# A convolutional attention's projection in plain fp32, and its probabilities turned over 113 rows

**Trace summary.** The page is one execution under the profiler, slowest core; times in us unless marked ns, Lnnn a source line. Parts: engine busy times, 40 slices in busy tenths (PEclk is TensorE's granted clock), DMA queues, the critical chain, the costliest instruction groups (busy, mean ns, idle before and its releaser), DMA issues. The chain is left out here.

```text
span 271.4 us, 6799 instructions; the slowest of 8 cores (270.5 to 271.4 us)
## 1 busy us (share of the span) xinstructions
PE 246.0 (91%) x2278; PEld 202.7 (75%) x2278; DVE 191.7 (71%) x511; ACT 203.7 (75%) x538; POOL 189.3 (70%) x200
## 2 busy tenths in 40 slices
...
GB/s 129 159 260 235 1 123 196 2 120 2 0 30 93 1 62 0 2 4 0 123 57 2 2 4 1 98 80 0 58 64 1 0 2 58 21 2 27 32 2 63
DMA packets 12877, 14.38 MB, mean 53 GB/s; under 512 B 1786, under 2 KB 11976, under 8 KB 12844
## 3 DMA queue, kind: packets, MB, share of 16 engines
...
## 5 line engine op out<-in xcount | busy, mean ns | idle before, releaser
L1081 PE MATMUL ring_ps<-w,h 128*128 128x256 f32 x192 | 45.3, 379 | 0.0
L2044 POOL TENSOR_TENSOR acc<-acc,tmp 128x256 f32<-128x256 f32 x48 | 35.0, 730 | 7.5 <-issue 1.8
L1081 PEld LDWEIGHTS ring_ps<-w,h 128*128 128x128 f32 x192 | 36.4, 190 | 5.1
L1977 POOL TENSOR_TENSOR logit<-logit,lmax 128x784 f32<-128x784 f32 x16 | 25.3, 1586 | 10.0 <-DVE lmax L1633 10.0
L1984 POOL TENSOR_TENSOR prob<-prob,rden 128x784 f32<-128x784 f32 x16 | 27.8, 1741 | 6.4 <-DVE rden L1642 6.4
L1889 POOL TENSOR_TENSOR z_r<-z_ss,minus_half 128x2 f32<-128x2 f32 (+1 forms) x25 | 17.4, 696 | 19.3 <-ACT z_sq_out L1397 19.2
L1397 ACT ACTIVATE z_sq_out<-ring_ps,root_eps 128x256 bf16<-128x256 f32 x48 | 22.3, 473 | 10.9 <-PE ring_ps L1081 10.0
L844 PE MATMUL ring_ps<-xn,wqkv 128*128 128x392 f32 (+2 forms) x80 | 27.1, 489 | 1.9 <-DVE xn L1612 1.9
L1855 DVE TENSOR_TENSOR z_s<-z_r,g_w 128x2 f32<-128x2 f32 x24 | 7.9, 328 | 27.9 <-POOL z_r L1889 22.4
L1340 ACT ACTIVATE h_sq_out<-ring_ps,root_eps 128x256 bf16<-128x256 f32 x48 | 22.6, 486 | 4.2 <-PE ring_ps L773 3.7
L1889 POOL TENSOR_TENSOR h_r<-h_ss,minus_half 128x2 f32<-128x2 f32 (+1 forms) x25 | 17.4, 698 | 8.9 <-ACT h_sq_out L1340 8.9
...
## 6 DMA issues: line engine op xcount, KB each, us to landing
...
```

The lines of the kernel that those rows point to most:

```text
L1081: mm = pe.matmul(to[:, e * C:(e + 1) * C], h[:, row, tok], w2[:, row, :], start=False, stop=(e == 1 and c == CC - 1))
L1977: pool.tensor_tensor(logit[:, p % 2, :, :], logit[:, p % 2, :, :], lmax[:, p % 2, :].unsqueeze(2).to_broadcast([P, HEADS, N]), ALU.subtrac ...
L2044: pool.tensor_tensor(mine, mine, tmp[:, n % SLOTS, :], ALU.add).then_inc(combined.sem, 1)
```

**Timings so far.**

| what | value |
|---|---|
| time, median of 3 runs | 273.85 us (273.14 to 273.87) |
| span of the profiled execution, slowest core | 271.4 us |
| spans of the eight cores | 270.5 to 271.4 us |
| TensorE (PE) busy | 246.0 us, 91% of the span |
| ScalarE (ACT) busy | 203.7 us, 75% |
| VectorE (DVE) busy | 191.7 us, 71% |
| GpSimd (POOL) busy | 189.3 us, 70% |
| `prob_t`, the copies of the turned probabilities, 128x512 | 32 on ScalarE, 608 ns each, 17.6 us |

**Reference program.**

```python
def conv_attention(x):                       # x: images, 49, 256
    q, k, v = split_heads(group_norm(x) @ qkv_w.T + qkv_b)     # 16 heads of 16
    attn = softmax(q * 16 ** -0.5 @ k.T + position_bias)       # 49 x 49 a head
    out = merge_heads(attn @ v)
    return out @ proj_w.T + proj_b

x = x + conv_attention(x)
t = x + causal_attention(layer_norm(x))      # 49 tokens an image
y = t + experts(layer_norm(t))               # top 2 of 4, two layers each
```

**Change tried.** The projection becomes two plain fp32 matmuls a pair. With it go the halves of its weights and of the attention's output: one copy on ScalarE (`o_out`) stands where a copy and a subtraction stood. The raw weights get a buffer of their own, `proj_w`. The transposes of the probabilities take rows 0 to 112 (`QROWS` = 113), so that each gives 113 columns instead of 128, and the copies behind them are narrower. In the schedule the names that fall away are taken out and `out_hi` becomes `o_out`; the order of all others is the same.

```diff
+QROWS = HALF + N
...
-        proj_hi = sb("proj_hi", [P, CC, C], F32R)
-        proj_lo = sb("proj_lo", [P, CC, C], F32R)
+        proj_w = sb("proj_w", [P, CC, C])
...
-        prob_t = sb("prob_t", [P, 2, HEADS // 2, P])
+        prob_t = sb("prob_t", [P, 2, HEADS // 2, QROWS])
...
-        o_h = sb("o_h", [P, 2, CC, PT], F32R)
-        o_l = sb("o_l", [P, 2, CC, PT], F32R)
+        o = sb("o", [P, 2, CC, PT])
...
-            "attend": lambda i: (o_l_ready, i + 1),
+            "attend": lambda i: (o_ready, i + 1),
...
-                        mm = pe.transpose(to[:, j * P:(j + 1) * P],
-                                          prob[:, p % 2, heads, :].rearrange("p h n -> p (h n)"), ident[:, :])
+                        mm = pe.transpose(to[:, j * QROWS:(j + 1) * QROWS],
+                                          prob[0:QROWS, p % 2, heads, :].rearrange("p h n -> p (h n)"), ident[0:QROWS, 0:QROWS])
...
-                    pe.wait_ge(o_l_ready.sem, o_l_ready.at(s, p + 1))
+                    pe.wait_ge(o_ready.sem, o_ready.at(s, p + 1))
                     if s.block("B") == 0:
-                        pe.wait_ge(proj_split.sem, proj_split.at(SETUP, 1))
-                    split_product(to[0:PT, 0:C], lambda c: o_h[:, p % 2, c, :], lambda c: o_l[:, p % 2, c, :],
-                                  lambda c: proj_hi[:, c, :], lambda c: proj_lo[:, c, :]).then_inc(projected.sem, 1)
+                        pe.wait_ge(proj_loaded, LOADED[proj_loaded])
+                    for c in range(CC):
+                        mm = pe.matmul(to[0:PT, 0:C], o[:, p % 2, c, :], proj_w[:, c, :], start=(c == 0), stop=(c == CC - 1))
+                    mm.then_inc(projected.sem, 1)
...
-                def proj_hi_out(s, _):
-
-                    act.wait_ge(proj_loaded, LOADED[proj_loaded])
-                    act.activation(proj_hi[:, :, :], raw_proj, ACT.Copy).then_inc(proj_hi_ready.sem, 1)
...
-                                   bank(s, "turn_probs", i), ACT.Copy).then_inc(prob_t_ready.sem, 1)
+                                   bank(s, "turn_probs", i)[:, 0:4 * QROWS], ACT.Copy).then_inc(prob_t_ready.sem, 1)
...
-                def out_hi(s, p):
+                def o_out(s, p):
...
-                    act.activation(o_h[:, p % 2, :, :].rearrange("p c q -> p (c q)"),
-                                   bank(s, "attend", p)[:, 0:CC * PT], ACT.Copy).then_inc(o_h_ready.sem, 1)
+                    act.activation(o[:, p % 2, :, :].rearrange("p c q -> p (c q)"),
+                                   bank(s, "attend", p)[:, 0:CC * PT], ACT.Copy).then_inc(o_ready.sem, 1)
...
-                def proj_lo_out(s, _):
-
-                    dve.wait_ge(proj_hi_ready.sem, proj_hi_ready.at(s, 1))
-                    dve.wait_ge(v_b_projected.sem, v_b_projected.at(s, 1))
-                    dve.tensor_tensor(proj_lo[:, :, :], raw_proj, proj_hi[:, :, :].bitcast(F32),
-                                      ALU.subtract).then_inc(proj_split.sem, 1)
...
-                def out_lo(s, p):
-
-                    dve.wait_ge(o_h_ready.sem, o_h_ready.at(s, p + 1))
-                    if projected.due(s, p - 1):
-                        dve.wait_ge(projected.sem, projected.at(s, p - 1))
-                    dve.tensor_tensor(o_l[:, p % 2, :, :].rearrange("p c q -> p (c q)"),
-                                      bank(s, "attend", p)[:, 0:CC * PT],
-                                      o_h[:, p % 2, :, :].rearrange("p c q -> p (c q)").bitcast(F32),
-                                      ALU.subtract).then_inc(o_l_ready.sem, 1)
```

More of the change, by code:

```diff
@@ L134 @@
 v_bias:0:0 q_out:0:0 load_xf:1:0 qkv:0:2 load_xt:0:0 load_w:0:3 gn_scale:0:1 qkv:0:3 k_out:0:0 qkv:0:4 load_w:0:4
[L135 to L178, removed]
+q_out:0:1 k_out:0:1 qkv:0:5 q_out:0:2 qkv:0:6 q_out:0:3 gn_sums:1:0 gn_square:1:0 qkv:0:7 k_out:0:2 v_bias_out:0:0
@@ new lines @@
+tail_masks:0:0 scores:0:0 proj_bias:0:0 k_out:0:3 residual_bias:0:0 v:0:0 add_rpb:0:0 row_max:0:0 scores:0:1 shift:0:0
+add_rpb:0:1 zero_v:0:0 exp:0:0 row_max:0:1 scores:0:2 y_product:0:0 sum_probs:0:0 shift:0:1 v_place:0:0 add_rpb:0:2
+v:0:1 scale_probs:0:0 row_max:0:2 exp:0:1 y_hi:0:0 sum_probs:0:1 shift:0:2 gn_stat:1:0 scores:0:3 y_lo:0:0
+turn_probs:0:0 scale_probs:0:1 add_rpb:0:3 turn_probs:0:1 probs_out:0:0 row_max:0:3 v_place:0:1 turn_probs:0:2
+gn_moments:1:0 turn_probs:0:3 probs_out:0:1 m_product:0:0 gn_center:1:0 exp:0:2 gn_rstd:1:0 probs_out:0:2 load_xf:2:0
@@ new lines @@
+load_w:0:5 w1_center:0:0 attend:0:0 m_hi:0:0 probs_out:0:3 o_out:0:0 attend:0:1 shift:0:3 sum_probs:0:2 o_out:0:1
+project:0:0 load_w:0:6 exp:0:3 scale_probs:0:2 m_lo:0:0 project:0:1 sum_probs:0:3 turn_probs:0:4 gn_scale:1:0
+turn_probs:0:5 residual:0:0 scale_probs:0:3 qkv:1:0 gn_square:2:0 probs_out:0:4 residual:0:1 probs_out:0:5 w1_off:0:0
+turn_probs:0:6 turn_probs:0:7 probs_out:0:6 b1_center:0:0 qkv:1:1 probs_out:0:7 q_out:1:0 ln1_rstd:0:0 gn_sums:2:0
+ln1_rstd:0:1 attend:0:2 q_out:1:1 attend:0:3 o_out:0:2 qkv:1:2 o_out:0:3 ln1_shift:0:0 ln1_shift:0:1 w1_center:0:1
@@ new lines @@
+gn_stat:2:0 qkv:1:3 k_out:1:0 gn_moments:2:0 project:0:2 b2_center:0:0 gn_rstd:2:0 project:0:3 k_out:1:1 v:1:0
+residual:0:2 b2_off:0:0 v_place:1:0 scores:1:0 gn_center:2:0 w1_off:0:1 v:1:1 be2_hi:0:0 residual:0:3 load_xf:3:0
+ln1_norm:0:0 load_xt:1:0 ln1_norm:0:1 ln1_rstd:0:2 add_rpb:1:0 ln1_rstd:0:3 turn_xn1:0:0 turn_xn1:0:1 ln1_shift:0:2
+ln1_shift:0:3 be2_lo:0:0 ln1_norm:0:2 scores:1:1 row_max:1:0 ln1_norm:0:3 turn_xn1:0:2 xn1_out:0:0 gn_scale:2:0
+w1_sums:0:0 xn1_out:0:1 xn1_out:0:2 add_rpb:1:1 shift:1:0 v_place:1:1 xn1_lo:0:0 turn_xn1:0:3 row_max:1:1 scores:1:2
@@ new lines @@
+xn1_out:0:3 b1_off:0:0 exp:1:0 xn1_lo:0:1 qkv:2:0 xn1_lo:0:2 xn1_lo:0:3 b2_hi:0:0 sum_probs:1:0 shift:1:1 u:0:0
+add_rpb:1:2 u:0:1 scale_probs:1:0 u_out:0:0 b1_shift:0:0 w2_center:0:0 scores:1:3 u_out:0:1 exp:1:1 w2_center:0:1
+score1:0:0 gn_square:3:0 sum_probs:1:1 q_out:2:0 v1:0:0 b2_lo:0:0 turn_probs:1:0 mask1:0:0 scale_probs:1:1
+turn_probs:1:1 probs_out:1:0 qkv:2:1 add_rpb:1:3 probs_out:1:1 shift1:0:0 v1_out:0:0 w2_center:0:2 turn_probs:1:2
+exp1:0:0 turn_probs:1:3 row_max:1:2 probs_out:1:2 turn_p1:0:0 probs_out:1:3 v1:0:1 row_max:1:3 shift:1:2 q_out:2:1
@@ new lines @@
+p1_out:0:0 gn_sums:3:0 attend:1:0 v1_out:0:1 shift:1:3 attend:1:1 exp:1:2 qkv:2:2 sum_probs:1:2 residual_bias:1:0
+exp:1:3 attend1:0:0 o_out:1:0 sum_probs:1:3 o_out:1:1 k_out:2:0 attend1:0:1 qkv:2:3 scale_probs:1:2 sum1:0:0 t2:0:0
+project:1:0 scale_probs:1:3 k_out:2:1 t2:0:1 project:1:1 residual:1:0 store_t2:0:0 turn_probs:1:4 turn_probs:1:5
+turn_probs:1:6 residual:1:1 probs_out:1:4 ln1_rstd:1:0 gn_stat:3:0 gate_sums:0:0 scores:2:0 gn_moments:3:0
+ln1_rstd:1:1 w1_sums:0:1 ln1_shift:1:0 add_rpb:2:0 gn_rstd:3:0 ln1_norm:1:0 probs_out:1:5 ln1_shift:1:1 row_max:2:0
@@ new lines @@
+load_t2:0:0 probs_out:1:6 turn_probs:1:7 gn_center:3:0 scores:2:1 probs_out:1:7 gate_shift:0:0 attend:1:2 b1_shift:0:1
+shift:2:0 attend:1:3 o_out:1:2 add_rpb:2:1 v:2:0 o_out:1:3 ln1_norm:1:1 exp:2:0 w2_center:0:3 v:2:1 sum_probs:2:0
+v_place:2:0 row_max:2:1 scores:2:2 v_place:2:1 gn_scale:3:0 project:1:2 add_rpb:2:2 shift:2:1 turn_xn1:1:0 project:1:3
+residual:1:2 xn1_out:1:0 scale_probs:2:0 scores:2:3 exp:2:1 residual:1:3 turn_xn1:1:1 load_xt:2:0 qkv:3:0 xn1_out:1:1
+ln1_rstd:1:2 add_rpb:2:3 ln1_rstd:1:3 w2_off:0:0 qkv:3:1 ln1_shift:1:2 ln1_shift:1:3 row_max:2:2 ln1_norm:1:2
@@ new lines @@
+ln1_norm:1:3 gate_bias:0:0 xn1_lo:1:0 shift:2:2 q_out:3:0 turn_xn1:1:2 xn1_lo:1:1 turn_xn1:1:3 xn1_out:1:2 qkv:3:2
+xn1_out:1:3 xn1_lo:1:2 residual_bias:2:0 q_out:3:1 xn1_lo:1:3 ln2_stats:0:0 u:1:0 k_out:3:0 u:1:1 sum_probs:2:1
+ln2_rstd:0:0 qkv:3:3 u_out:1:0 u_out:1:1 w1_bias:0:0 score1:1:0 k_out:3:1 row_max:2:3 scale_probs:2:1 turn_probs:2:0
+mask1:1:0 turn_probs:2:1 shift:2:3 turn_probs:2:2 exp:2:2 turn_probs:2:3 scores:3:0 probs_out:2:0 sum_probs:2:2
+shift1:1:0 probs_out:2:1 v1:1:0 exp:2:3 add_rpb:3:0 scale_probs:2:2 probs_out:2:2 sum_probs:2:3 probs_out:2:3
@@ new lines @@
+scores:3:1 v1_out:1:0 w1_hi:0:0 attend:2:0 ln2_shift:0:0 w1_bias:0:1 attend:2:1 o_out:2:0 turn_probs:2:4 o_out:2:1
+scale_probs:2:3 ln2_norm:0:0 turn_probs:2:5 project:2:0 row_max:3:0 project:2:1 w1_lo:0:0 residual:2:0 probs_out:2:4
+turn_xf:0:0 gate_hi:0:0 probs_out:2:5 turn_xf:0:1 residual:2:1 turn_probs:2:6 xf_hi:0:0 turn_probs:2:7 xf_hi:0:1
+exp1:1:0 v1:1:1 xf_lo:0:0 ln1_rstd:2:0 probs_out:2:6 xf_lo:0:1 ln1_rstd:2:1 probs_out:2:7 add_rpb:3:1 shift:3:0
+attend:2:2 v1_out:1:1 attend:2:3 ln1_shift:2:0 sum1:1:0 o_out:2:2 w1_hi:0:1 scores:3:2 w2_off:0:1 ln1_shift:2:1
@@ L179 @@
+turn_p1:1:0 o_out:2:3 project:2:2 w1_lo:0:1 p1_out:1:0 ln1_norm:2:0 project:2:3 residual:2:2 ln1_norm:2:1 attend1:1:0
 residual:2:3 turn_xn1:2:0 turn_xn1:2:1 ln1_rstd:2:2 h1:0:0 xn1_out:2:0 ln1_shift:2:2 exp:3:0 ln1_rstd:2:3 base:0:0
@@ L189 @@
 ln2_rstd:1:0 exp:3:3 turn_g:0:0 score1:2:0 v1_out:2:0 ln2_shift:1:0 sum_probs:3:2 g_out:0:0 h_out:0:3 sum_probs:3:3
[L190 to L203, removed]
@@ L204 @@
```

(45 more changed lines are left out.)

49 lines of the change are left out of this document (25 added, 24 removed).

**After the run.** About level: a run takes 0.36% less time than it did.

The kernel with the change takes 273.06 us as a median against 274.01 us before (20 runs each): a ratio of 0.9964, with a 95% interval of 0.9952 to 0.9975. Predicted were 272.8 us, 1 us less than before; the measured gain is 0.95 us by the medians. In the two profiled executions the median of the spans of the eight cores goes from 270.8 to 269.6 us; 0.4 us of that has come about by 26 us, where four cores of the kernel before had run at a granted clock of 0.81 from 20 to 24 us.

What follows compares the result with a forecast made beforehand. The prediction took VectorE as the limit from 20 to 100 us and TensorE from 100 to 165 us. TensorE's 0.5 us more in each stretch, against VectorE's 1.5 to 2 us less, gave some 1 us less: 272.8 us, range 270.6 to 275.2.

Steps and rivals of the forecast that it cites:

- TensorE is full behind 100 us, VectorE is the fuller one before: From 100 to 165 us TensorE is busy 64.53 of 65 us; from 20 to 100 us VectorE 75.24 of 80 us.
- The plain projection costs TensorE 0.16 us more a pair, 2.5 us in all: In the projection, two plain fp32 matmuls take 0.88 us a pair against 0.72 us for six split ones.
- The narrower transposes give back 1.5 us: 128 probability transposes on TensorE: 2.0 us saved if columns set the pace, nothing if weight loads do; 1.5 us taken.
- TensorE ends with 1 us more, half of it in its full stretch, half before: TensorE's net added work: 0.5 us more where it is full, 0.5 us more before that.
- Of VectorE's 3 us before 100 us, 1.5 to 2 us come through: About 3 us of VectorE's removed subtractions lie before 100 us; about 1.5 to 2 us less time was expected there.
- ScalarE's narrower copies are off the path: ScalarE's copies of the turned probabilities shrink by an eighth, off the path; no gain in time was given.
- the way from the attention to the projection loses one engine's step: The wait between attention and projection loses one engine's step; no size was given.
- the sum of 1 us less: Whole kernel: TensorE's added time against VectorE's gain, some 1 us less, 272.8 us.
- its sign: Whole kernel expected faster, with chances of 0.48 for faster, 0.25 for the same and 0.27 for slower.

**Why the prediction came out right in its total, and where two of its terms were too large.**

The main cause of the measured gain is VectorE. The change takes sixteen subtractions of about 0.34 us off it, and in two stretches, around 45 us and around 88 us, VectorE had no idle time: there a pair of them, 0.27 us each, makes the kernel 0.54 us shorter, once in either stretch. With that subtraction alone put back behind each attention output, its result used by nobody, the gain within the trace falls from 0.84 us to 0.09 us (from the third addition of the position bias to the last ordinary multiplication in the experts, median of eight cores). The mean span of all cores over the timed runs is then 270.8 us, against 269.9 us with the change and 271.1 us before. With the subtraction put back twice the kernel takes 276.48 us against 273.38 us.

Point by point:

- *TensorE is full behind 100 us, VectorE is the fuller one before.* Right. TensorE was busy 64.53 of 65 us there and is 64.75 of 65 now; taking work off TensorE alone (the transposes over 113 rows, with the narrower copies behind them) won nothing up to 92 us and 0.31 us behind it. The Trainium skill says on its page "Perfetto Trace Analysis", section "Optimization Strategy", that a kernel can have several regimes whose most contended engine differs. This trace agrees: VectorE is the busiest from 20 to 100 us (75.24 of 80 us, TensorE 72.61), TensorE from 100 to 165 us (64.53 of 65 us).
- *The plain projection costs TensorE 0.16 us more a pair, 2.5 us in all.* The work was read nearly right: 0.13 us a pair (0.86 us against 0.73 us), 2.1 us in all. The Trainium skill has fp32 in four passes through the array ("FP8 and Floating Point Precision", section "TensorE Precision Notes"). Here a matmul of 256 columns takes 0.43 us in fp32 and 0.12 us in fp32r, 3.7 times as long, which is near that; against three split matmuls it is only a fifth more.
- *The narrower transposes give back 1.5 us.* Right as work: 97 ns instead of 109 ns each, 128 times; a weight load's record lasts 141 ns before and after, so the loads didn't set the pace.
- *So TensorE ends with 1 us more, half of it in its full stretch, half before.* This term was too large. What of TensorE's work reaches the end is a fraction: with the projection as six fp32r matmuls over the high halves alone, which is the old price on TensorE without VectorE's subtraction, the kernel gains 0.53 us more within the trace (0.60 us on the six cores that kept full clock), so the projection's 2.1 us cost 0.5 to 0.6 us; with the transposes over 128 rows again it loses 0.39 us, so their 1.5 us bring 0.39 us, the narrower copies behind them included. Together 0.1 to 0.2 us instead of 1 us. The half "before 100 us" was no cost up to 92 us, since VectorE paces that part: there the kernel with six fp32r matmuls was no further ahead than the change.
- *Of VectorE's 3 us before 100 us, 1.5 to 2 us come through.* Too large as well: 1.0 us by 92 us, of which 0.75 us are left at the end. The step that failed is the one from busy share to path. Of the 3 us, 1.2 us lie around 37 us, where VectorE then waits 1.40 us instead of 0.17 us for ScalarE's exponentials and so for GpSimd. The pair of subtractions at 76 us stood in an unbroken run of VectorE, and still nothing of it was won: a gap of 0.30 us opened behind it. Only the four at 45 and 88 us stood in such a run and had no wait open behind them.
- *ScalarE's narrower copies are off the path, and the way from the attention to the projection loses one engine's step.* No size was given for either. The copies went from 608 to 559 ns, 8% and not an eighth, and are a part of the 0.39 us above. The shorter way was kept when the subtraction was put back, since the projection then still waited for ScalarE's copy alone; of the gain 0.09 us was left. What the shorter way brings by itself no run shows.

Both errors had about the same size, 0.8 to 0.9 us too much cost and 0.75 to 1.25 us too much gain, and so the sum of 1 us less was met: 0.95 us by the medians. Its size is luck; its sign and its main cause are not. The parts measured one by one, 0.75 us from VectorE less 0.1 to 0.2 us on TensorE, make 0.5 to 0.6 of the 0.84 us within the trace; where the other 0.2 to 0.3 us come from is not shown.

What stays open: the three kernels with a part of the change measured ratios of 0.997 to 0.998, with intervals that overlap each other and that of the full change. Their order rests on the traces and on the mean spans of all cores in the timed runs: 270.8 us with the subtraction back, 270.7 us with only the transposes narrower, 270.4 us with only these put back to 128 rows, 269.9 us with the change, and 271.0 to 271.1 us before. The kernel with the subtraction back was expected at 1.000 or more by time and took 0.9974 (0.9954 to 0.9995). Its mean span is only 0.3 us below that of the kernel before, but its slowest cores are 0.6 us faster: before, a core with a mean granted clock of 0.985 or less was the slowest in 16 of 33 runs, and here there was none. Why the clock held is not shown.
